# Earlier sends, a shorter wait for the first loads, later ternary pieces and filler products in a four-stage kernel

**Trace summary.** One profiled execution on the slowest core, in us unless ns is written; L12 is line 12 of the kernel. 1 busy time (PEld: TensorE's weight loads), 2 busy tenths in 40 slices (PEclk: granted clock), 3 DMA queues, 4 the chain that ended last, 5 costly groups with the idle time before them and its releaser, 6 DMA issues.

```text
span 894.0 us, 18246 instructions
## 1 busy us (share of the span) xinstructions
PE 714.3 (80%) x5240; PEld 564.5 (63%) x5240; DVE 561.4 (63%) x1669; ACT 505.4 (57%) x986; POOL 361.4 (40%) x644
## 2 busy tenths in 40 slices
PE   5667655640987876698999999999999999996664
PEld 4546644530766754586887888788878887874311
DVE  4769866651323433533578777877787778776863
ACT  5667655420421311234567877787778777875763
POOL 2524666755021211133563535453535353534210
PEclk9785555655889997898999999999999999999865
DMA  7555664226144243372334435354535354434321
GB/s 236 183 186 168 220 190 146 102 100 186 38 83 125 41 107 93 100 132 37 61 60 63 85 75 80 67 84 67 89 69 85 61 89 74 73 52 68 71 53 47
DMA packets 154572, 88.28 MB, mean 99 GB/s; under 512 B 104924, under 2 KB 149615, under 8 KB 154481
## 3 DMA queue, kind: packets, MB, share of 16 engines
q1 hardware_dynamic: 138801, 66.86, 30.7%
q0 software_dynamic: 14304, 18.92, 12.7%
q10 hardware_dynamic: 1376, 1.36, 0.6%
HBM read 33.50 MB, written 31.32 MB: 73 GB/s over the span
## 4 chain that ended last, share of the span: by engine, by line
PE 54%; POOL 13%; issue 9%; DVE 8%; DMA 7%; ACT 5%; SPq 3%; ACTq 0%; POOLq 0%; DVEq 0%
PE ps L1352 52%; POOL sent L593 7%; PE ps L1355 2%; POOL w2l L576 2%; DMA xe_all<-in_L_ffn_w_up 1%; SPq L449 1%; POOL w1l L576 1%; DMA xe_all<-in_L_ffn_w_gate 1%; POOL x_rows L630 1%; DMA xe_all<-in_L_ffn_w_down 1%; ACT hh L886 1%; DVE stat L964 1%; ACT hq L891 1%; SPq L536 1%; DVE hh L1234 1%
## 5 line engine op out<-in xcount | busy, mean ns | idle before, releaser
L1352 PE MATMUL ps<-bxT,w1h 128*128 128x256 f16 x1248 | 220.9, 284 | 53.5 <-ACT hid L817 33.6
L630 POOL DMA_INDIRECT x_rows<-by,meta x78 | 125.4, 1608 | 336.4 <-ACT by L828 310.6
L817 ACT ACTIVATE hid<-ps,bcols 128x256 f32<-128x256 f32 x312 | 127.1, 469 | 134.2 <-DVE hidl L1158 96.7
L1352 PE MATMUL ps<-bxT,w1l 128*128 128x256 f16 x624 | 176.6, 283 | 0.0
L1352 PEld LDWEIGHTS ps<-bxT,w1h 128*128 x1248 | 124.6, 102 | 80.6 <-issue 55.6
L1352 PE MATMUL ps<-w2h,hidh 128*128 x624 | 171.0, 274 | 0.0
L1352 PE MATMUL ps<-w2l,hidh 128*128 x624 | 170.5, 273 | 0.0
L1352 PE MATMUL ps<-w2h,hidl 128*128 x624 | 170.5, 273 | 0.0
L1156 DVE CAST hidh<-hid 128x512 f16<-128x512 f32 x156 | 67.1, 430 | 89.7 <-ACT hid L817 50.6
L1158 DVE TENSOR_TENSOR hidl<-hid,hidh 128x512 f16<-128x512 f32 x156 | 108.0, 692 | 5.4
L593 POOL DMA_INDIRECT sent<-rows,x_slot x64 | 64.1, 1001 | 28.4 <-issue 17.0
(11 more groups left out here) (193 smaller groups left out, 1293.9 us busy)
## 6 DMA issues: line engine op xcount, KB each, us to landing
stage<-in_L_ffn_w SPq DMA_DIRECT2D x32, 512.0 KB, 4.5
xa<-in_x SPq DMA_DIRECT2D x8, 512.0 KB, 4.7
x_rows<-xa SPq DMA_DIRECT2D x8, 512.0 KB, 5.2
xe_all<-x_rows SPq DMA_DIRECT2D x16, 256.0 KB, 2.9
out<-xe_all SPq DMA_DIRECT2D x16, 256.0 KB, 2.4
xe_all<-in_L_ffn_w_gate SPq DMA_DIRECT2D x4, 512.0 KB, 4.9
xe_all<-in_L_ffn_w_up SPq DMA_DIRECT2D x4, 512.0 KB, 5.8
xe_all<-in_L_ffn_w_down SPq DMA_DIRECT2D x4, 512.0 KB, 4.6
```

The costliest lines, as they stand in the source:

```text
L630: g.indirect_dma_start(x1_rows, bass.IndirectOffsetOnAxis(tail_ids(meta[n % 2][:], U32)[:, h, :], 0), by[:, h, :], None, compute_op=ALU.ad ...
L817: last = a.activation(hid[nth % 2][:, c, :], ps[:, nth % 3, c * BLK:(c + 1) * BLK], ACT.Gelu_apprx_tanh, bias=bcols[:, bass.ds(e * KH + (3 ...
L1352: return nc.tensor.matmul(out_, lhsT, rhs, start=first, stop=last)
```

**Starting point.**

| what | value |
| --- | --- |
| median of 3 runs | 896.29 us |
| profiled execution, its own time | 895.89 us |
| its span in the trace | 894.0 us |
| PE, DVE, ACT, POOL busy | 714.3, 561.4, 505.4, 361.4 us |
| 100 to 125 us: PE, DVE, ACT, POOL busy | 12.36, 17.21, 12.89, 15.12 us at a granted clock of 0.57 |
| 210 to 220 us: PE busy | 0.00 us at 0.50 |
| 300 to 350 us: PE busy, matmuls | 35.34 us, 283 at 0.88 |
| 500 to 600 us: PE busy, matmuls | 100.00 us, 825 at 1.00 |
| POOL sends (L593), 64 of them | 64.1 us, mean 1001 ns, 28.4 us idle before them |
| loads of ternary pieces, 250 to 361 us (chain of waits) | 4.25 to 6.31 us each |

**Computes.**

```python
# x (4, 1024, 256) f32, ctx (4, 77, 256) f32
x = x + xattn0(layernorm(x), ctx)      # scores on ctx, softmax, times ctx
x = x + moe(layernorm(x))              # 8 experts, top 2, H = 1024:
#   w1 (8, 256, 1024), b1, GELU, w2 (8, 1024, 256), b2, weighted by the softmax of the router
x = x + xattn1(ctx, ctx, layernorm(x)) # k, v from ctx, q from x, output projection
x = x + bitffn(layernorm(x))           # rows rounded to 8-bit integers; weights rounded to -1, 0, 1:
#   weight_quant(w): scale = 1 / clip(mean(|w|), 1e-5); clip(round(w * scale), -1, 1) / scale
#   h = relu(g)**2 * u; out = bitlinear(h, w_down)
```

**Modification.**

- GpSimd sends a part in one run of eight, before the three low halves of the period, which stood between and ahead of the sends. SyncE loads a part of x before the four weight pieces of the period.
- SyncE, ScalarE and GpSimd no longer wait at the end of routing for all sends (and SyncE for all low halves and pads). SyncE waits for six of the eight parts, and for the rest ahead of the load of block 16. VectorE waits for the stored parts and low halves before it signals the tables. The pads go out on SyncE during blocks 0 to 3. The send buffers move in on-chip memory, away from what the first blocks write.
- The ternary pieces: two loads before the blocks; sums behind the splits of blocks 0 to 2 (before: ahead of those of 1 to 3), rounding behind those of 3 to 5, the last subtraction on ScalarE; SyncE asks for them ahead of the block load; the total on TensorE comes after the widening of block 4.
- TensorE runs five products of constants (128x512, bfloat16) ahead of the last wait of five steps of each part, into a bank that the step then overwrites.

```diff
 TILE0 = FIRST + 5
-SUMS, MEANS, QUANTS, TURNS = (1, 2, 3), 4, (5, 6, 7), 8
+SUMS, MEANS, QUANTS, TURNS = (0, 1, 2), 3, (3, 4, 5), 6
+PADS, WHOLE = (0, 1, 2, 3), 3 * PARTS // 4
 STEPS = TILE0 + TILES + 2
 HALF = H // 2
 NROW = 3 * KD + E * KH
...
+FILL = 5
...
+        rows = pair_sb("rows", [P, TJ, ROW], U16, s1)
+        x_slot = pair_sb("x_slot", [P, TJ * TOP], U32, s1)
+        zrow = sb("zrow", [P, 2, ROW], U16, s1)
         xa = [sb(f"xa{n}", [P, TJ, D], F32, s1) for n in range(XA)]
...
             for n in range(PERIODS):
                 if part_at(n, "store") is not None:
                     store_x1(part_at(n, "store"))
-                more = part_at(n, "weights")
-                if more is not None:
-                    load_piece(4 * more)
-                    load_piece(4 * more + 1)
                 if n and part_at(n, "load") is not None:
                     load_x(part_at(n, "load"))
-                if more is not None:
-                    load_piece(4 * more + 2)
-                    load_piece(4 * more + 3)
-
-            pads(sp, range(0, E // 2))
+                if part_at(n, "weights") is not None:
+                    for q in range(4):
+                        load_piece(4 * part_at(n, "weights") + q)
+
             sp.wait_ge(b2_saved, 32)
             for s in range(2):
-                sp.wait_ge(rows_sent[s], SENT)
-            for n in range(STAGES):
-                sp.wait_ge(low_done[n], PIECES // STAGES)
-            sp.wait_ge(pads_sent, 16 * E + 16)
+                sp.wait_ge(rows_sent[s], SENT // PARTS * WHOLE)
             sp.wait_ge(tables, 1)
             def load_block(n):
...
                 sp.wait_ge(tern_quant, n + 1)
                 sp.dma_start(tern_piece(tern_rows[n // 2], n), tern_shape(ternq[n % 2], n)).then_inc(tern_saved[n % 2], 16)
+            tern_in_piece(0)
+            tern_in_piece(1)
             for n in range(2, 4):
                 sp.wait_ge(hid_mm, PAIRS * (n - 1))
                 load_block(n)
...
                     output(unit_at(n, "store"))
                 if 0 < n < NBLK - 1:
                     load_meta(n + 1)
+                if n + 1 in SUMS:
+                    tern_in_piece(2 * SUMS.index(n + 1))
+                    tern_in_piece(2 * SUMS.index(n + 1) + 1)
+                if n + 1 in QUANTS:
+                    tern_in_piece(6 + 2 * QUANTS.index(n + 1))
+                    tern_in_piece(6 + 2 * QUANTS.index(n + 1) + 1)
+                if n in QUANTS:
+                    tern_out_piece(2 * QUANTS.index(n))
+                    tern_out_piece(2 * QUANTS.index(n) + 1)
+                if n + 4 == 4 * WHOLE - 8:
+                    for s in range(2):
+                        sp.wait_ge(rows_sent[s], SENT)
+                    sp.wait_ge(pads_sent, 16 * E + 16)
                 if n + 4 < NBLK:
                     sp.wait_ge(hid_mm, PAIRS * (n + 3))
                     load_block(n + 4)
                 if unit_at(n, "turn_xq") is not None:
                     turned_integers(unit_at(n, "turn_xq"))
-                if n + 1 in SUMS:
-                    tern_in_piece(2 * SUMS.index(n + 1))
-                    tern_in_piece(2 * SUMS.index(n + 1) + 1)
-                if n in QUANTS:
-                    tern_out_piece(2 * QUANTS.index(n))
-                    tern_out_piece(2 * QUANTS.index(n) + 1)
-                if n + 1 in QUANTS:
-                    tern_in_piece(6 + 2 * QUANTS.index(n + 1))
-                    tern_in_piece(6 + 2 * QUANTS.index(n + 1) + 1)
+                if n in PADS:
+                    pads(sp, range(2 * PADS.index(n), 2 * PADS.index(n) + 2))
                 if n == TURNS:
                     for s in range(2):
                         sp.wait_ge(tern_saved[s], 16 * 3)
-                    for n, turned in enumerate((wgT, wuT, wdT)):
-                        sp.dma_start_transpose(out=turned[:], in_=tern_rows[n]).then_inc(tern_back, 16)
+                        sp.wait_ge(rows_sent[s], SENT)
+                    sp.wait_ge(pads_sent, 16 * E + 16)
+                    for w, turned in enumerate((wgT, wuT, wdT)):
+                        sp.dma_start_transpose(out=turned[:], in_=tern_rows[w]).then_inc(tern_back, 16)
             for s in range(2):
                 sp.wait_ge(out_done[s], 16 * UNITS // 2)
...
                 o.did(g.iota(tail_ids(rows[s][:]), [[P, TJ], [0, 1]], base=u * TJ * P, channel_multiplier=1))
                 o.clear()
-            def send(u, ns):
+            def send(u):
                 s = u % 2
                 pool.wait_ge(placed, u + 1)
                 pool.wait_ge(rows_low, u + 1)
-                for n in ns:
+                for n in range(TJ * TOP):
                     g.indirect_dma_start(sent, bass.IndirectOffsetOnAxis(x_slot[s][:, n:n + 1], 0),
                                          rows[s][:, n // TOP, :], None).then_inc(rows_sent[s], 16)
...
                 more, u = part_at(n, "halves"), part_at(n, "send")
                 if u is not None:
                     numbered(u)
+                    send(u)
                 if more is not None:
-                    low_half(4 * more + 1)
-                if u is not None:
-                    send(u, range(0, TJ * TOP // 2))
-                if more is not None:
-                    low_half(4 * more + 2)
-                    low_half(4 * more + 3)
-                if u is not None:
-                    send(u, range(TJ * TOP // 2, TJ * TOP))
+                    for q in range(1, 4):
+                        low_half(4 * more + q)
             o = Order(pool, pool_order3)
-            for n in range(XA):
-                pool.wait_ge(x1_out[n], 16 * len(range(n, PARTS, XA)))
-
-            for s in range(2):
-                pool.wait_ge(rows_sent[s], SENT)
+            pool.wait_ge(tables, 1)
             g.memset(xn3[:, :, D - 1:D], 1.0).then_inc(consts_made, 1)
             def step(instruction):
...
                     high_half(4 * more + 3)
-            pads(act, range(E // 2, E))
-
-
             act.wait_ge(tables, 1)
-            for s in range(2):
-                act.wait_ge(rows_sent[s], SENT)
             def gelu_pair(n, p, e):
...
                     act.wait_ge(hqT_made[(t - 1) % 2], 16 * ((t - 1) // 2) + 16)
                 act.wait_ge(h_round, t + 1)
                 a.activation(hq[:], hh[:], ACT.Identity, bias=unmagic[:, 0:1]).then_inc(hq_made, 1)
+
+            def tern_values(n):
+
+                act.wait_ge(tern_clip, n + 1)
+                if n >= 2:
+                    act.wait_ge(tern_saved[n % 2], 16 * (n // 2))
+                a.activation(ternq[n % 2], tern[n % 2], ACT.Identity, bias=unmagic[:, 0:1]).then_inc(tern_quant, 1)
             def expert_of(n):
                 return act.value_load(block_expert[0:1, n:n + 1], min_val=0, max_val=E - 1)
...
                     exps3(unit_at(n, "exps"))
                 if t is not None:
                     rounded(t)
+                if n in QUANTS:
+                    tern_values(2 * QUANTS.index(n))
+                    tern_values(2 * QUANTS.index(n) + 1)
             weighted(NBLK - 1, e_done)
             for n in range(NBLK, STEPS):
                 t = tile_at(n - TILE0 - 1)
...
             step(v.tensor_tensor(at, nth_block[0:1, :], ps[0:1, 4, 128:128 + NBLK + ST], ALU.add))
             v.tensor_copy(block_expert[:], ps[0:1, 4, 64:64 + NBLK + ST])
             step(v.scalar_tensor_tensor(at, full, float(VOID // BLK), at, ALU.mult, ALU.max))
+            for n in range(XA):
+                dve.wait_ge(x1_out[n], 16 * len(range(n, PARTS, XA)))
+            for n in range(STAGES):
+                dve.wait_ge(low_done[n], PIECES // STAGES)
             v.tensor_scalar(block_row[:], at, float(VOID // BLK), float(BLK), ALU.min, ALU.mult).then_inc(tables, 1)
             dve.wait_ge(tables, 1)
             o.clear()
...
                 step(v.tensor_scalar(wmean[:], tmean[:], 1.0 / (D * H), Q_EPS, ALU.mult, ALU.max))
                 v.reciprocal(tscale[:], wmean[:]).then_inc(tern_mean, 1)
-            def tern_values(n):
+            def tern_clipped(n):
                 w = tern[n % 2]
                 dve.wait_ge(tern_mean, 1)
                 dve.wait_ge(tern_in[n % 2], 16 * (3 + n // 2) + 16)
                 step(v.tensor_scalar(w, w, tscale[:, n // 2:n // 2 + 1], MAGIC, ALU.mult, ALU.add))
-                step(v.tensor_scalar(w, w, MAGIC - 1.0, MAGIC + 1.0, ALU.max, ALU.min))
-                if n >= 2:
-                    dve.wait_ge(tern_saved[n % 2], 16 * (n // 2))
-                v.tensor_scalar(ternq[n % 2], w, MAGIC, None, ALU.subtract).then_inc(tern_quant, 1)
+                v.tensor_scalar(w, w, MAGIC - 1.0, MAGIC + 1.0, ALU.max, ALU.min).then_inc(tern_clip, 1)
             for p in range(PAIRS):
                 split(0, p)
             for n in range(NBLK):
                 t, more = tile_at(n - TILE0 - 1), n + 1 < NBLK
-                if n in SUMS:
-                    tern_sums(2 * SUMS.index(n))
```

(56 more changed lines are left out.)

**Effect.** The kernel now needs 6.5% less time.

The kernel takes 836.83 us (median of 4 runs, 836.04 to 838.04) where the kernel before takes 896.25 us beside it; the ratio over all runs is 0.9353, with a 95% interval of 0.931 to 0.9395 (one of the four runs before took 890.07 us, so the medians alone give 0.934). The span in the trace falls from 894.0 to 834.9 us, by 59.1 us.

The account below looks back on a forecast made before the run. The prediction took TensorE as the bound of the later stage, kept waiting in three stretches; 16 + 11 + 29 = 56 us off 896.3, with products of constants at zero, gave 840 us, range 820 to 862.

Parts of the forecast that it names:

- the sum: Whole kernel: 16 us from routing, 11 from the hand-over and 29 from ternary pieces, 56 us off 896.3.
- Ternary term: Ternary pieces in the blocks: TensorE's 33.6 us of waits for the GELU nearly all go, 5 us kept for new waits: 29 us.
- Hand-over term: From routing to the first expert product: waiting for six parts suffices, so loads follow the tables: about 11 us.
- Routing term: Routing, parts 0 to 3 of the sends: period falls from 23.0 us to 18 to 19 us, about 16 us in all.
- four periods: Routing, parts 0 to 3 of the sends: the count of shortened periods, together giving about 16 us.
- The forecast other side: Routing: half clock, 25 products make TensorE bound periods at some 30 us; about 900 us; slower by over 0.2%: chance 0.03.

**Why the sum was near and two of its terms were not.**

**The main cause: the ternary pieces no longer hold TensorE, 44.4 of 59.1 us.** With this part of the change alone, the kernel takes 853.06 us beside 899.5 us, and it is 624.8 us from the first expert product to the end, as in the whole change (624.2 us; before, 668.6 us). Before, SyncE and VectorE, each in its own order, closed a ring: SyncE asked for a piece behind the load of a block that waits for TensorE, and VectorE stood still for that piece ahead of the splits that TensorE waits for. The chain of waits of the kernel before shows one turn, from the block load to the next products:

```profile
249.52 1.23 SPq L449
250.79 0.58 SPq L498
251.42 5.48 DMA xe_all<-in_L_ffn_w_gate
...
258.06 0.43 DVE hidh L1156
258.51 0.70 DVE hidl L1158
...
259.76 0.47 ACT hid L817
260.37 6.92 PE ps L1352 x36
```

VectorE's idle time ahead of the first sum of this piece, by the timeline of the same kernel:

```profile
255.48 1.22 DVE L1258 TENSOR_REDUCE tsum<-xe_all 128x1 f32<-128x1024 f32 x1 [11.84 <-DMA xe_all<-in_L_ffn_w_gate]
```

With the rest of the ternary change in place, breaking either link is enough. With SyncE's requests moved ahead of the block load but the sums still ahead of the splits, it is 618.1 us from the first expert product to the end; with the sums behind the splits but the requests late, 629.1 us. What the last subtraction on ScalarE and the first two early loads give by themselves no run shows.

**Ternary term: the mechanism right, the size too small.** The prediction took 33.6 us of TensorE's waits for the GELU less 5 us for new ones, 29 us; the block stage became 44.4 us shorter. For the waits it was near: 5.6 us of them are left, and TensorE's idle time fell by 31.1 us over the same 1610 matmuls. A further 13.9 us are busy time: these matmuls run at a mean granted clock of 0.91 in the stretch with gaps and of 0.98 without them, and the sum had no term for that. Placing the sums behind the splits, which the prediction counted as help, costs 6.1 us beside the requests alone in the traces, and 4.8 us in the median time (836.83 against 832.08 us): the scaling and clipping come after the splits, ScalarE's last subtraction waits for them, and the next GELU stands behind it (5.6 us of TensorE's waits against 1.1 us).

**Hand-over term: right.** Loading the first block when six of eight parts are sent was put at 11 us. With the wait for all eight put back, the first product starts 11.4 us later and the kernel takes 847.19 us, 10.4 us more. The wait of 9.2 us for the sends, which the prediction named, is not all of it: in the kernel before the tables were there at 206.85 us, and SyncE was still issuing pads until 209.99 us before that wait began.

**Routing term: wrong, 16 us forecast, 3.3 us measured** (14.76 us to the first product less 11.45 us). The prediction shortened four periods by 4 us each: with the eight sends in front, ScalarE's cast would find its send buffer free, and GpSimd's own work would fit into 18 to 19 us. The cast still waits 21.0 us for landed sends (38.1 us before), and three things stand in the term's place.

First, the period fell from 23.0 us to 20.4 us, not to 18 or 19. The sum gave GpSimd 17 us and took VectorE to run freely beside it. It does not: the first step of the roots (the inverse square roots of the layernorm, on 8 numbers per partition) takes 3.99 us at 99.29 us, until the low halves on GpSimd end at 103.24 us, and only then does VectorE work out the places that the next sends need. The same step stands in each of the four periods of parts 0 to 3 (3.99, 3.23, 4.38 and 4.64 us), each time until GpSimd is through; in the kernel before only the first of these periods has such stops (1.64, 2.84 and 2.04 us). The Trainium skill, in "SBUF — State Buffer" (section "Who interferes with whom"), says that VectorE and GpSimd share a pair of ports to on-chip memory, and that where a VectorE instruction needs the pair, the engine that issues first holds it for the whole instruction while the other is blocked; the trace agrees, and shows the waiting step held over two GpSimd instructions in a row. Why VectorE comes to this step so late is another link: in the first three periods its chain of waits passes through a load of x of 4.83, 5.34 and 4.26 us. Which of the two, the stop or the load, would have to go for a shorter period, no run shows.

Second, "four periods" was a miscount. GpSimd's first sends of parts 0 and 4, before:

```profile
84.06 1.89 POOL L593 DMA_INDIRECT sent<-rows,x_slot  x1 [3.40 <-DVE x_slot L1070]
...
168.27 0.99 POOL L593 DMA_INDIRECT sent<-rows,x_slot  x1 [0.87 <-POOL rows L584]
```

and of parts 0, 1 and 4 after:

```profile
86.09 1.89 POOL L597 DMA_INDIRECT sent<-rows,x_slot  x1 [6.87 <-DVE x_slot L1070]
...
106.64 1.73 POOL L597 DMA_INDIRECT sent<-rows,x_slot  x1 [3.31 <-DVE x_slot L1070]
...
167.70 1.74 POOL L597 DMA_INDIRECT sent<-rows,x_slot  x1 [3.26 <-DVE x_slot L1070]
```

From part 0 to part 4 it is 84.2 us before and 81.6 us after: before, the fourth distance was already only 15.1 us, since no low half stood ahead of part 4, and after the change the last low halves stand ahead of it. In all, three shorter distances give 7.9 us and the one behind part 4 gives 2.7 us, the fourth loses 5.3 us, and the first send comes 2.0 us later: the last send starts 3.2 us earlier (212.26 in place of 215.43 us).

Third, the products of constants were counted as zero and cost about 4 us: without them the first product starts at 206.70 in place of 210.66 us and the kernel takes 833.21 in place of 836.83 us. They do lift the clock between 100 and 175 us from 0.50 to 0.57 up to 0.78 to 0.83, but the period there does not follow TensorE (20.3 us without, 20.4 us with them). Early in the stage, where TensorE's step is on the chain, each group of five adds about 1 us, and the first send already starts 3.9 us later (86.09 against 82.23 us).

With the eight sends split again by the low halves, and all else as changed, the first product starts 11.0 us later and the periods are 23.6 to 24.9 us, so the step was worth making. SyncE's new order of loads and the pads in the blocks were not run alone.

**The sum.** 44.4 + 11.4 + 3.3 makes 59.1 us against 56 us forecast. That the total is near is luck: a term 15 us too small and one 13 us too large cancel. The forecast other side, products that make TensorE the bound of every period, did not come about: between 100 and 175 us TensorE was busy 53.3 of the 75 us.

What stays open: how much shorter the routing period would be if VectorE were never stopped. Moving the low halves between the fourth and the fifth send moved the stop to steps of the router (6.98, 6.45, 5.80 and 4.44 us) and brought the wait of the cast back, and the kernel took 843.96 us.

**What to carry to other kernels.**

A stall that goes around through two in-order engines can be cut on either one, so cut it where the cheap side is: here, with the rest of the ternary change in place, asking for a load ahead of a request that waits was enough for all of the gain, and the second cut cost some 5 to 6 us. Price a gap in a stage of matrix products with the products behind it as well: here 31 us of gaps had 14 us of slower products beside them. Before a period is put at the sum of one engine's work, look for small VectorE steps that last as long as GpSimd's work beside them, and do not fill a wait of TensorE with work where its own step is on the chain.

**What the runs showed of the hardware.**

- A VectorE step that takes 0.16 us where nothing holds it stood 3.99 us, and in another order one that takes 0.18 us stood 6.98 us, while GpSimd ran its element-wise subtractions back to back (2.1 us each); neither got in between two of them. In the kernel before, one did: a step that began at 89.16 us ended at 92.00 us, when the first of two subtractions had ended at 91.92 us, and the next step then stood for the second (2.04 us).
- Indirect sends on GpSimd keep to about 0.97 us each with a gap of 0.30 us, but the first one of a run often takes 1.7 to 1.9 us (86.09 us: 1.89 us, 106.64 us: 1.73 us).
- In the first blocks, which now hold the pads too, the DMA share is 0.58 in place of 0.40, over a stretch that is 45 us shorter, and TensorE shows no wait for the load of a block. How much of the share is the pads' no run shows.
